# Mixture-of-experts kernel: expert list ahead of ranks, rows ahead of tile outputs, and an earlier join in the two wide stages

### Which function is being tuned?

```python
def ffn(x, router_w, w1, w2, w3):            # blocks 2 and 3
    flat = x.reshape(-1, C)
    probs = softmax(flat @ router_w.T)
    topk_probs, topk_idx = top_k(probs, 2)
    topk_probs = topk_probs / (sum(topk_probs) + 1e-9)
    gates = einsum('nk,nke->ne', topk_probs, one_hot(topk_idx, 8))
    h1, h3 = einsum('nc,ehc->neh', flat, w1), einsum('nc,ehc->neh', flat, w3)
    y = einsum('neh,ech->nec', silu(h1) * h3, w2)
    return einsum('ne,nec->nc', gates, y)
for conv, ffn in blocks:
    x = x + conv(layernorm_channels(x))
    t = tokens(x)
    x = image(t + ffn(layernorm(t)))
```

### What does the change do?

It has three parts. The operations that make the expert list, with the few on counts that it needs, now stand ahead of the wait for the rank matmul. All 72 row sends of the second half go ahead of the first tile output (before: 20 ahead of the first, then 10 ahead of each), and the ring of tile outputs has 28 buffers in place of 20. The join of the first half in the last stage ends its eight steps within 6 tiles from tile 60 on; the divisor was 66 tiles, by which three of the eight steps fell within the 20 tiles that were left and five behind the last one.

```diff
-YRING = 20
-ROWS_PER = 10
-JOIN_AT, JOIN_OVER = 60, 66
+YRING = 28
+ROWS_PER = TOPK * NT
+JOIN_AT, JOIN_OVER = 60, 6
...
                     v.tensor_tensor(incl[:, :, :], incl[:, :, :], cnt, ALU.subtract).then_inc(s["cnt_read"], 1)
-                    yield ROUTE + 19
-                    v.wait_ge(s["rank_ps"], turn(s["rank_ps"]))
-                    v.wait_ge(s["cnt_read"], turn(s["cnt_read"]))
-                    link(v.tensor_tensor(incl[:, :, :], incl[:, :, :], rank, ALU.add))
...
                     link(v.tensor_tensor(cv, bc(off, MAXE), bt(kc("thr"), E), ALU.is_gt))
                     link(v.tensor_reduce(tiles, cv, AX.X, ALU.add))
                     link(v.tensor_tensor_scan(ends, one.broadcast_to([P, E]), tiles, 0.0, ALU.mult, ALU.add))
+                    if h > 0:
+                        link(v.tensor_scalar(seg[:, 2 * E:], ends, seg[:, 2 * E - 1:2 * E], None, ALU.add))
+                        ev = eidf[:, 0:E * NEID].rearrange("p (t e) -> p t e", e=E)
+                        link(v.tensor_tensor(ev, bt(seg[0:1, 2 * E:], NEID), bc(kc("tile", 1), E), ALU.is_le))
+                        link(v.tensor_reduce(eidb, ev, AX.X, ALU.add))
+                        link(v.tensor_tensor(eidr, eidr, eidb, ALU.add))
+                        link(v.tensor_scalar(eidr, eidr, float(E - 1), None, ALU.min))
+
+                        link(v.tensor_copy(eidw, eidr[:, WORD - 1::UNROLL]))
+                        for k in reversed(range(WORD - 1)):
+                            link(v.scalar_tensor_tensor(eidw, eidw, float(E), eidr[:, k:k + TILES - UNROLL + 1:UNROLL], ALU.mult, ALU.add))
+                        v.tensor_copy(eid[:, :], eidw).then_inc(s["route_ready"], 1)
+                    yield ROUTE + 19
+                    v.wait_ge(s["rank_ps"], turn(s["rank_ps"]))
+                    v.wait_ge(s["cnt_read"], turn(s["cnt_read"]))
+                    link(v.tensor_tensor(incl[:, :, :], incl[:, :, :], rank, ALU.add))
...
-                        link(v.tensor_scalar(seg[:, 2 * E:], ends, seg[:, 2 * E - 1:2 * E], None, ALU.add))
...
-                    (the same lines from "ev =" to "route_ready", behind the positions)
```

More of the change, by code:

```diff
@@ L1324, in route @@
                         return
[L1325 to L1334, removed]
                 def prep(l, h):
```

### What did one profiled run look like?

The page is one execution under the profiler, slowest core; times in us unless marked ns, Lnnn a source line. Parts: engine busy times, 40 slices in busy tenths (PEclk is TensorE's granted clock), DMA queues, the critical chain, the costliest instruction groups (busy, mean ns, idle before and its releaser), DMA issues.

```text
span 2030.8 us, 47407 instructions
## 1 busy us (share of the span) xinstructions
PE 1452.7 (72%) x16020; PEld 1087.5 (54%) x16020; DVE 1687.7 (83%) x2922; ACT 1281.8 (63%) x2367; POOL 938.8 (46%) x899
## 2 busy tenths in 40 slices
PE   3648899526777776688349999995331449999994
PEld 2545444515333343344248888884221248888884
DVE  5676888697778858888669999999868769999998
ACT  1026899212999967499228888886320138888883
POOL 1003778100233311167027777656216757777653
PEclk9756999575999967699559999997655669999997
DMA  8000000000000100000001111210300011111212
GB/s 324 1 0 29 2 29 2 0 0 0 29 29 29 57 1 1 1 22 27 8 15 42 42 41 42 81 32 8 130 0 18 22 32 43 42 41 41 79 33 99
DMA packets 49470, 74.98 MB, mean 37 GB/s; under 512 B 13636, under 2 KB 34235, under 8 KB 46590
## 3 DMA queue, kind: packets, MB, share of 16 engines
q1 hardware_dynamic: 28354, 42.26, 6.5%
q0 software_dynamic: 20896, 29.73, 4.3%
HBM read 39.88 MB, written 33.08 MB: 36 GB/s over the span
## 4 chain that ended last, share of the span: by engine, by line
PE 37%; DVE 17%; issue 4%; ACT 2%; DMA 0%; POOLq 0%; POOL 0%; DVEq 0%; SPq 0%; ACTq 0%
PE bank L1843 13%; PE bank L1844 11%; PE bank L1860 5%; PE bank L1862 3%; DVE tmp L1181 2%; DVE x L1483 2%; PE bank L1715 1%; PE bank L1564 1%; PE bank L1814 1%; DVE xn L1003 1%; DVE st L1001 1%; DVE tmp L1154 1%; ACT hl L868 1%; DVE xn L1022 1%; DVE st L1002 1%
## 5 line engine op out<-in xcount | busy, mean ns | idle before, releaser
L689 POOL TENSOR_TENSOR x<-x,ysb 128x256 f32<-128x256 f32 x248 | 232.8, 939 | 620.9 <-DVE ysb L1489 603.6
L636 POOL DMA_INDIRECT rows<-rowsb,pos x288 | 306.7, 1065 | 205.7 <-DVE pos L1310 119.2
L868 ACT ACTIVATE hb<-bank,bias_sb 128x512 f32<-128x512 f32 x432 | 315.2, 730 | 85.0 <-issue 42.0
L675 POOL DMA_INDIRECT y<-w,ids x256 | 283.8, 1109 | 136.2 <-DVE w L1381 71.5
L1843 PE MATMUL bank<-xT,uA_ 128*114 128x256 f16 x960 | 258.0, 285 | 5.3
L1843 PE MATMUL bank<-xT,gA_ 128*114 128x256 f16 x960 | 251.2, 286 | 5.9 <-issue 3.6
L1844 PE MATMUL bank<-xT,uB_ 128*114 128x256 f16 x960 | 253.3, 278 | 0.0
L1391 DVE TENSOR_TENSOR act<-bank,act 114x512 f32<-114x512 f32 x320 | 219.8, 687 | 36.0 <-PE bank L1844 16.6
L885 ACT ACTIVATE act<-bank 114x512 f32<-114x512 f32 x320 | 191.2, 597 | 81.6 <-PE bank L1844 67.2
L1844 PE MATMUL bank<-xT,gB_ 128*114 128x256 f16 x960 | 242.3, 275 | 0.0
L1860 PE MATMUL bank<-dW_,hl 114*128 x1920 | 229.1, 220 | 3.1 <-DVE hl L1395 3.1
(11 more groups left out here) (389 smaller groups left out, 3461.8 us busy)
## 6 DMA issues: line engine op xcount, KB each, us to landing
stage<-up SPq DMA_DIRECT2D x8, 1368.0 KB, 7.1
xs<-rows SPq DMA_DIRECT2D x160, 65.0 KB
rows<-land POOLq DMA_DIRECT2D x8, 1137.5 KB, 16.7
rows<-rowsb,pos POOLq DMA_INDIRECT x288
y<-w,ids POOLq DMA_INDIRECT x256, 2.3
stage<-down SPq DMA_DIRECT2D x2, 1368.0 KB
rowsb<-y SPq DMA_DIRECT2D x4, 640.0 KB, 6.2
x<-tokens SPq DMA_DIRECT2D x2, 1152.0 KB, 7.1
```

The source lines that it names most:

```text
L636: pool.indirect_dma_start(rows_d[l - SPARSE], bass.IndirectOffsetOnAxis(pos[h][:, k, j:j + 1], 0), words(h)[:, j * RW // 2:(j + 1) * RW // ...
L675: pool.indirect_dma_start(y_d, bass.IndirectOffsetOnAxis(ids[:, t * SUB + u:t * SUB + u + 1], 0), ysb[r][:, u * C:(u + 1) * C], None, boun ...
L689: pool.tensor_tensor(xv, xv, tg[u % 2], ALU.add).then_inc(s["added"], 1)
L868: ins = a.activation(dst[:, 0:SPAN * P], PB[w % 3][:, :], ACT.Gelu, scale=1.0 / WSCALE, bias=b1T[l][:, at:at + 1])
```

### How long did it take before?

| what | before |
|---|---|
| median of 3 runs | 2027.19 us (2026.78 to 2030.93) |
| profiled execution: its own time; span of its records | 2032.62 us; 2030.8 us |
| busy: TensorE, VectorE, ScalarE, GpSimd | 1452.7, 1687.7, 1281.8, 938.8 us |
| granted TensorE clock, mean; from 1070 to 1090 us | 0.826; 1.00 |
| in 1090 to 1110 us (20 us of wide tiles): TensorE, VectorE busy | 19.73, 19.02 us |
| first product of the wide stages starts at | 1056.24 us, 1660.93 us |
| VectorE's wait just before it | 5.39 us, 5.41 us |
| last tile's output summed by VectorE at | 2005.10 us |

### Did it help?

New time over old: 0.996, so close to no change.

| | before | after |
|---|---|---|
| median of 20 runs each | 2028.32 us (2026.01 to 2038.74) | 2021.40 us (2015.15 to 2030.58) |
| ratio to before, 95% interval | | 0.996 [0.9949, 0.9972], that is 8.1 us less (5.7 to 10.3); the medians lie 6.9 us apart, the means 8.0 us |
| profiled execution: its own time; span | 2032.62; 2030.8 us | 2020.80; 2018.6 us |
| granted TensorE clock, mean | 0.826 | 0.837 |

The timeline of VectorE at the first wide stage's start answers to the earlier trace rows. In brackets stands the idle time ahead of an instruction.

What follows compares the result with a forecast made beforehand. VectorE's chain of small operations ahead of each wide stage, then the pace of the tiles, set the end. Gains of 11.8 us less 2.5 us for the join, about 9.3 us, gave 2018.0 us, range 2013.0 to 2023.5.

Steps and rivals of the forecast that it cites:

- The start of a stage: At each wide stage's start, the earlier list covers VectorE's 5.4 us and 0.52 us waits: about 5.9 us a stage.
- The rank and position work that had to cover the wait: On VectorE at a stage's start: some 8 us would run while TensorE and ScalarE fill the pipeline.
- The rows: GpSimd's 72 row sends: end after some 98 us, earlier than before; with 28 buffers no output should wait.
- The join: Join's eight operations, 10.9 us together, spread over six tiles of the last stage: charged 2.5 us.
- strongest case against itself: Moved join delays last tile in full (7.2 us); late positions and outputs hold tiles another 6 us: about 2028.5 us.
- VectorE's slack over 20 tiles: In the last stage's tiles, 3.93 us of VectorE against about 4.3 us a tile leaves some 8 us.
- The place behind the last tile: Join work behind the last tile, until 2012.64, was free: VectorE still waited 3.96 us there for returned outputs.

### Why was the prediction right in direction and near in size, and which of its steps failed?

It was forecast that the change makes the kernel 9.3 us faster, by 11.8 us gained at the starts of the two wide stages and 2.5 us lost to the moved join. Measured were 8.1 us (5.7 to 10.3). The main cause is the expert list: with it ahead of the ranks, each wide stage comes from the end of the count to VectorE's first product in 12.3 us in place of 18.4 us, 12.2 us in all. The rest of the change keeps that gain or takes from it. In the table a start runs from the end of the count to the first product, and the tiles run from there to the sum of the last of the 80 tiles:

| kernel | start 1 | tiles 1 | start 2 | tiles 2 | ratio to before |
|---|---|---|---|---|---|
| before | 18.41 | 342.53 | 18.41 | 344.17 | 1 |
| list alone | 12.31 | 349.50 | 12.30 | 350.60 | 1.002 |
| rows ahead and ring of 28 alone | 18.41 | 342.84 | 18.43 | 343.86 | 0.9994 |
| list, rows ahead, ring of 28 | 12.29 | 342.23 | 12.29 | 343.46 | 0.994 |
| join in six tiles alone | 18.49 | 342.77 | 18.32 | 351.11 | 1.004 |
| whole change | 12.31 | 342.43 | 12.30 | 350.80 | 0.996 |
| whole change, ring of 20 | 12.31 | 350.22 | 12.29 | 356.11 | 1.0031 |
| whole change, join over 20 tiles | 12.30 | 342.27 | 12.30 | 347.09 | 0.9948 |

(us; worked out from the starts of the same instructions in each timeline.)

**The start of a stage: right.** The forecast was 5.9 us a stage, from the 5.4 us in which VectorE stood until its first product and the 0.5 us wait for the rank matmul. Measured were 6.1 us. The rank and position work that had to cover the wait was put at some 8 us, which by the forecast's own figures is 7.1 us; it took 6.7 us, and that was enough. In the profile of the changed kernel TensorE began its tiles at 1038.55 us, while VectorE was still at ranks and positions until 1044.18 us, and two products then ran with no wait ahead of them; before, VectorE waited 5.39 us there. The tiles did not give it back: the first stage's 80 tiles took 342.43 us against 342.53 us.

**The rows: right in numbers, wrong in weight.** The forecast had GpSimd's 72 sends of the second half's rows end after about 98 us and no tile output wait. They ran from 1044.96 to 1143.27 us, 98.3 us, and the first stage's tiles were not held. But the forecast's sum gave the row order and the ring no term and did not say that the gain hangs on them. They are neutral only beside the old list, where they changed nothing (0.9994). With the list alone the kernel was not faster at all (1.002): the tiles started 6.1 us earlier, the second half's last row send started 3.6 us later (126.8 us after the count, before 123.2 us), and what slack there had been was gone: TensorE stood 5.41 us in the first stage and 5.1 us in the second for the load of the first tile that holds them. Behind the first of these waits the granted clock was 0.50 (1165.60 to 1168 us), against 1.00 ahead of it. In all the tiles took 7.0 and 6.4 us more, over the 12.2 us of the starts. So the list makes the gain and the row order lets it through. The ring belongs to the row order in the same way: in the whole change with 20 buffers in place of 28, VectorE waited 8.5 and 4.7 us for a buffer, the tiles took 7.8 and 5.3 us more, and the kernel was slower than before (1.0031).

**The join: mis-sized.** The forecast charged 2.5 us for moving the join's eight steps on VectorE into six tiles; it cost 6.6 us in the tiles (6.9 us alone on the kernel before, which it made about 8 us slower). The forecast's strongest case against itself had put 7.2 us there, and that part of it came nearly true. The step that failed is that VectorE's slack over 20 tiles, put at some 8 us, would take up most of the work. Its own figures (4.3 less 3.93 us a tile) give 7.4 us, and 3.5 us left of the 10.9 us of the eight steps rather than 2.5 us; but the larger error is to count the slack over 20 tiles. The windows of the changed kernel show why that is wrong: the first is the tiles of the join, the second the 12 tiles behind them.

```profile
1900.07:1934.22 34.15, 27.90 (x304) 23.05 (x302) 33.95 (x50) 23.30 (x49) 17.50 (x15) 1.00 0.10 27
1934.22:1984.72 50.50, 49.92 (x594) 45.16 (x592) 48.62 (x85) 44.02 (x97) 27.61 (x24) 1.00 0.10 27
```

(Columns: window, its us, busy us and instructions of TensorE, its weight loads, VectorE, ScalarE and GpSimd, granted clock, DMA share, GB/s.) In the first window VectorE is full (33.95 of 34.15 us) and TensorE is not (27.90 us): it waits for VectorE's products to free the banks that its matmuls write to, most often so (waits within 1880 to 1960 us: total us, times, longest):

```profile
PE bank L1844 <- DVE act L1392: 4.3, 5, 1.1
```

In the second TensorE is full (49.92 of 50.50 us), 4.21 us a tile, so what it lost cannot be won back, however free VectorE is there. The code gives TensorE two banks for each of the two matmul results that a product needs, so it can run no more than about two groups ahead of VectorE. That slack therefore counts in the tiles around a step, and not over 20 of them, is argued from the code and these waits; no run with more banks was made. What a run shows is the spacing: spread evenly over 20 tiles, the same eight steps cost 3.6 us more than the old spread (which had three of them in the tiles), instead of 7.3 us. One step in two or three tiles is partly taken up: a step in the kernel before, at 1918.78 us, made that tile 5.07 us long and the next 3.93 us, 9.0 us together, 0.6 us over two tiles of 4.21 us.

**The place behind the last tile: not always free.** The forecast took the old place of five join steps, behind the last tile, as free, since VectorE waited there. In the profile of the kernel before it nearly was: 11.50 us from the last tile's sum to the last join, against 11.34 us in the changed kernel, where VectorE is idle there. With the old join and all else changed, the last four output sends of GpSimd took 5.52 us beside VectorE's steps, against 3.92 us with VectorE idle, and that time was 13.14 us; with the old join it was also 12.92 us with the rows and the ring alone and 13.03 us with the list alone. In these three the first send began 0.1 us behind the start of a join step and took 1.97 to 1.98 us; in the kernel before it began 0.2 us ahead of that step and took 0.98 us. So against the join put back, the new place gives 1.8 us of its 7.3 us back. The join put back came out ahead of the whole change (0.994 [0.9921, 0.996] against 0.996 [0.9949, 0.9972]), though the intervals overlap.

**How much of the closeness is luck.** With 6.6 us in place of 2.5 us for the join, the forecast's own sum comes to 5.2 us, and in the two profiles the stretches that the change touches (starts, tiles and the time behind the last tile) add up to 5.8 us less than before. Some 2 us between these and the timed 8.1 us stay unexplained; they lie within the interval. That the timed change came as near to 9.3 us as it did is in part luck.

### What carries over to other kernels?

When an early signal lets one engine start sooner, look for what the new start will need next and when that arrives: here, with the list alone, the start moved 6.1 us ahead and the last rows of the second half went out 3.6 us later, 9.7 us together, and TensorE waited 5.4 us for them, so that only about 4 us of slack had been there. Do not count on the slack of the second-busiest engine added up over a long stretch; how far it carries over depends, as argued here, on the buffers between it and the busiest one. Here the same eight steps cost 3.6 us when spread over 20 tiles and 7.3 us, as much as the 7.2 us of work that had been moved in, when they filled VectorE for six tiles. A wait on one engine need not be a free place for its work, if another engine, whose end that wait is for, slows down beside it: here that cost next to nothing in one profile and 1.6 to 1.8 us in three.

### What did the runs show of the hardware?

GpSimd's indirect send of 128 outputs took 0.98 us with VectorE idle. In the changed kernel with the old join, the last four sends each began while a VectorE operation with two inputs in SBUF was under way, and each lasted for what was left of that operation and about 0.85 us more: 1.98 us with 1.13 us left, 1.22 us with 0.37 us left, 1.10 us with 0.24 us left and 1.22 us with 0.37 us left. In the whole trace of that kernel, 169 sends began with 0.2 to 0.4 us of such an operation left, and they lasted 0.85 us beyond it in the mean. In the kernel before, a send that began 0.2 us ahead of such an operation took 0.98 us. So what lengthens a send is the operation that is under way when it begins. The Trainium skill's page "GPSIMD Engine Reference" (section "Specifications") says that GpSimd's SBUF interfaces are shared with VectorE and that there is contention with vector instructions that have two inputs in SBUF; by that page such sends can lengthen, and the trace agrees, with the 0.98 us and the 1.10 to 1.98 us above. That the shared interface is what held them was not tested by itself.
